# A recommendation tower on one core: a group's second fold on GpSimd, and the embedding lookups spread one to a step over three buffers

**Profiler page.** The page is one execution under the profiler, slowest core; times in us unless marked ns, Lnnn a source line. Parts: engine busy times, 40 slices in busy tenths (PEclk is TensorE's granted clock), DMA queues, the critical chain, the costliest instruction groups (busy, mean ns, idle before and its releaser), DMA issues.

```text
span 1770.4 us, 27152 instructions
## 1 busy us (share of the span) xinstructions
PE 1703.8 (96%) x6935; PEld 1286.5 (73%) x6935; DVE 1547.5 (87%) x4024; ACT 1481.2 (84%) x5364; POOL 1365.0 (77%) x1091
## 2 busy tenths in 40 slices
PE   0799999999999999999999999999999999999998
PEld 0577777777777777777777777777777777777776
DVE  2488898998999899998989989899898889989895
ACT  2588888888888888888988898888888888888885
POOL 7499967988688976889679886898768998666650
PEclk9999999999999999999999999999999999999999
DMA  4222211221121221122112211212212221211100
GB/s 102 75 72 63 65 72 60 64 76 60 60 75 61 63 72 67 59 71 73 57 66 76 61 62 72 67 59 73 69 60 66 75 58 64 73 59 59 71 1 1
DMA packets 78480, 113.18 MB, mean 64 GB/s; under 512 B 8802, under 2 KB 30626, under 8 KB 78323
## 3 DMA queue, kind: packets, MB, share of 16 engines
q1 hardware_dynamic: 70131, 107.23, 17.0%
q0 software_dynamic: 8192, 4.21, 2.3%
HBM read 103.16 MB, written 8.26 MB: 63 GB/s over the span
## 4 chain that ended last, share of the span: by engine, by line
PE 72%; DVE 11%; ACT 6%; issue 6%; POOL 5%; DMA 0%; DVEq 0%; POOLq 0%; ACTq 0%
PE g_ps L737 20%; PE g_ps L738 20%; PE g_ps L739 20%; PE c_ps L722 10%; DVE run L567 7%; DVE run L575 4%; ACT scaled L437 3%; ACT g_ps L446 2%; POOL emb L330 2%; POOL z L351 1%; POOL scaled L344 1%; PE c_ps L715 1%; POOL z_far L356 0%; ACT xe L408 0%; POOL scaled L338 0%
## 5 line engine op out<-in xcount | busy, mean ns | idle before, releaser
L737 PE MATMUL g_ps<-w_hi,p_hi 128*128 128x512 f32 x2048 | 915.3, 447 | 12.9 <-DVE run L575 8.4
L437 ACT ACTIVATE scaled<-g_ps,emb 128x128 f32<-128x128 f32 x3072 | 886.6, 416 | 47.5 <-PE g_ps L739 44.4
L739 PE MATMUL g_ps<-w_hi,p_lo 128*128 128x512 f32 x2048 | 802.6, 392 | 0.0
L738 PE MATMUL g_ps<-w_lo,p_hi 128*128 128x512 f32 x2048 | 801.9, 392 | 0.0
L446 ACT ACTIVATE g_ps<-g_ps,emb 128x128 f32<-128x128 f32 x2048 | 590.4, 386 | 166.4 <-PE g_ps L739 166.1
L567 DVE SCALAR_TENSOR_TENSOR run<-g_ps,emb,run 128x128 f32<-128x128 f32 x2048 | 575.9, 343 | 56.0 <-PE g_ps L739 19.3
L737 PEld LDWEIGHTS g_ps<-w_hi,p_hi 128*128 128x128 f32 x2048 | 385.0, 188 | 179.4 <-issue 57.5
L344 POOL TENSOR_TENSOR scaled<-scaled 128x512 f32<-128x512 f32 x256 | 342.3, 1337 | 203.2 <-ACT scaled L437 185.1
L738 PEld LDWEIGHTS g_ps<-w_lo,p_hi 128*128 128x128 f32 x2048 | 385.5, 188 | 129.3 <-issue 60.8
L739 PEld LDWEIGHTS g_ps<-w_hi,p_lo 128*128 128x128 f32 x2048 | 384.5, 188 | 84.2
L575 DVE TENSOR_TENSOR run<-g_ps,run 128x512 f32<-128x512 f32 x512 | 352.4, 688 | 102.5 <-ACT g_ps L446 80.5
(11 more groups left out here) (107 smaller groups left out, 435.7 us busy)
## 6 DMA issues: line engine op xcount, KB each, us to landing
z<-x_rows SPq DMA_DIRECT2D x252, 256.0 KB
x_here<-x_rows SPq DMA_DIRECT2D x63, 256.0 KB
z_far<-x_rows SPq DMA_DIRECT2D x63, 192.0 KB
x_rows<-xt SPq DMA_DIRECT2D x126, 64.0 KB
emb<-tbl,ids_sb POOLq DMA_INDIRECT x256
z<-W_top SPq DMA_DIRECT2D x2, 512.0 KB, 5.5
z<-w_a SPq DMA_DIRECT2D x1, 256.0 KB, 2.5
z<-w_b SPq DMA_DIRECT2D x1, 192.0 KB, 2.6
```

The lines of the kernel that those rows point to most:

```text
L437: last = act.activation(scaled[:, step % SCALED_BUFS, (at * HPB + j) * N2:(at * HPB + j + 1) * N2], ring(step, slot)[:, j * N2:(j + 1) * N ...
L737: pe.matmul(to, hi, w_hi, start=True, stop=False)
L738: pe.matmul(to, hi, w_lo, start=False, stop=False)
L739: pe.matmul(to, lo, w_hi, start=False, stop=True).then_inc(ready, 1)
```

**Old kernel.**

| What | Value |
| --- | --- |
| time, median of 3 | 1772.38 us |
| the profiled execution: its time, its span | 1772.17 us, 1770.4 us |
| TensorE busy | 1703.8 us, 96% of the span |
| VectorE busy | 1547.5 us, 87% |
| ScalarE busy | 1481.2 us, 84% |
| GpSimd busy | 1365.0 us, 77% |
| mean granted TensorE clock | 0.999 |

**Computes.**

```python
e = jnp.stack([tbl_0[ids[:, 0]], ..., tbl_31[ids[:, 31]]], axis=1)     # 1024 x 32 x 32
x0 = prev = e
for W in (filter_0, filter_1):          # 1 x 1024 x 128 and 1 x 4096 x 128
    z = jnp.einsum('bhd,bmd->bhmd', x0, prev)
    cur = relu(jnp.einsum('bpd,pn->bnd', z.reshape(b, h * m, d), W[0]))
    prev = cur
    outs.append(cur)
z = jnp.sum(jnp.concatenate(outs, axis=1), axis=-1)                      # 1024 x 256
h = jnp.concatenate([z, dense_ctx], axis=1)
h = jnp.maximum(h @ W_top1 + b_top1, 0.0)                                # 272 -> 512
h = jnp.maximum(h @ W_top2 + b_top2, 0.0)                                # 512 -> 256
y = h @ W_top3
```

**Patch.** The rows get a third buffer. The lookups of a tile are placed one to a step over the 32 steps that end at the same step as before (the second tile's over 24 steps, from the first step of the run-in on). The semaphore of the lookups is split by the parity of the tile, and a buffer is waited for when a fourth tile comes round. The second fold of groups 0 to 62 moves from slot 21 of VectorE to GpSimd, in the second step of the next group; the fold of the last group stays on VectorE. The column sums are `sum1` and `sum2`, kept tile by tile as before; no line of theirs is in the diff.

```diff
-LOOKUP_STEPS = (PER_TILE - 3) * STEPS
+EMB_BUFS = 3
+LAST_LOOKUP = (PER_TILE - 3) * STEPS - 1
+LOOKUPS = {}
+for tile in range(1, TILES):
+    for field in range(FIELDS):
+        at = (tile - 1) * PER_TILE * STEPS + LAST_LOOKUP - (FIELDS - 1 - field)
+        if tile == 1:
+            at = -STEPS + (LAST_LOOKUP + STEPS) * field // (FIELDS - 1)
+        LOOKUPS.setdefault(at, []).append((tile, field))
...
-JOIN_SLOT = [5, 21, 29]
+JOIN_SLOT = [5, None, 29]
+SECOND_FOLD_BLOCK = 1
...
-        emb = sb("emb", [P, 2, FIELDS, DIM])
+        emb = sb("emb", [P, EMB_BUFS, FIELDS, DIM])
...
-        gathered = sem("gathered")
+        gathered = [sem("gathered_even"), sem("gathered_odd")]
...
+            def fold_runs(g):
+                runs = run[:, g % 2, :, :, :]
+                pool.wait_ge(runs_halved, g + 1)
+                pool.tensor_tensor(runs[:, :, 0, :], runs[:, :, 0, :], runs[:, :, 1, :], ALU.add)\
+                    .then_inc(layer2_ready, 1)
...
-                    if more and gt == 0 and c == 0:
+                    if g >= 1 and c == SECOND_FOLD_BLOCK:
+                        fold_runs(g - 1)
+                    for tile, field in LOOKUPS.get(g * STEPS + c, []):
...
-                        if tile == 0:
+                        if tile == 1 and field == 0:
                             pool.wait_ge(dense_t, 2)
                             pool.wait_ge(first_x_a, 3)
                             pool.wait_ge(first_x_v, 3)
-                        else:
-                            pool.wait_ge(ga_scaled, g * STEPS * A_BANKS)
-                            pool.wait_ge(added, g * STEPS * ACC_OPS)
-                    if more:
-                        start = FIELDS * (gt * STEPS + c) // LOOKUP_STEPS
-                        end = FIELDS * (gt * STEPS + c + 1) // LOOKUP_STEPS
-                        for field in range(start, min(end, FIELDS)):
-                            gather(tile + 1, field)
+                        if tile >= EMB_BUFS and field == 0:
+                            groups = (tile - EMB_BUFS + 1) * PER_TILE
+                            pool.wait_ge(ga_scaled, groups * STEPS * A_BANKS)
+                            pool.wait_ge(added, groups * STEPS * ACC_OPS)
+                        gather(tile, field)
...
                 if stage == 1:
+
                     dve.wait_ge(runs_halved, g + 1)
+                    dve.wait_ge(layer2_ready, g)
```

More of the change, by code:

```diff
@@ L164, in dlrm_tower @@
         h1 = [z[:, 0, :, :],
-              emb[:, :, :, :].rearrange("p t f d -> p (t f d)").rearrange("p (o b) -> p o b", b=HALF)]
+              emb[:, 0:2, :, :].rearrange("p t f d -> p (t f d)").rearrange("p (o b) -> p o b", b=HALF)]
         h1_hi, h1_lo = ([w[:, a * 4 * HALF:(a + 1) * 4 * HALF].rearrange("p (o b) -> p o b", b=HALF) for a in range(2)]
@@ L256, in scalar_of @@
             d, tile = step % DIM, step // DIM
-            return emb[:, tile % 2, slot * HPB + j, d:d + 1]
+            return emb[:, tile % EMB_BUFS, slot * HPB + j, d:d + 1]
         def ring(step, slot):
@@ L330, in gather @@
                 pool.indirect_dma_start(
-                    out=emb[:, tile % 2, field, :], out_offset=None, in_=tables[field],
+                    out=emb[:, tile % EMB_BUFS, field, :], out_offset=None, in_=tables[field],
                     in_offset=bass.IndirectOffsetOnAxis(ap=ids_sb[:, tile, field:field + 1].bitcast(U32), axis=0),
-                ).then_inc(gathered, 16)
+                ).then_inc(gathered[tile % 2], 16)
             def add_first(step):
@@ L365, in _ @@
                 gather(0, field)
-            pool.wait_ge(gathered, FIELDS * 16)
+            pool.wait_ge(gathered[0], FIELDS * 16)
             for steps in (slice(STEPS, 2 * STEPS), slice(2 * STEPS, DIM)):
@@ L369, in _ @@
             for g in range(-1, GROUPS):
-                tile, gt = max(g, 0) // PER_TILE, g % PER_TILE
-                more = g >= 0 and tile + 1 < TILES
                 for c in range(STEPS):
@@ L404, in copy_xe @@
             def copy_xe(tile):
-                act.wait_ge(gathered, (tile + 1) * FIELDS * 16)
+                act.wait_ge(gathered[tile % 2], (tile // 2 + 1) * FIELDS * 16)
                 act.wait_ge(xt_made, tile * PER_TILE - 1)
                 for steps in (slice(0, STEPS), slice(STEPS, DIM)):
-                    act.activation(xe[:, steps, :], emb[:, tile % 2, :, steps].rearrange("p f d -> p d f"), ACT.Copy)\
+                    act.activation(xe[:, steps, :], emb[:, tile % EMB_BUFS, :, steps].rearrange("p f d -> p d f"), ACT.Copy)\
                         .then_inc(xe_ready, 1)
@@ L497, in copy_first @@
                     .then_inc(first_x_a, 1)
-            act.wait_ge(gathered, FIELDS * 16)
+            act.wait_ge(gathered[0], FIELDS * 16)
             copy_first(0)
@@ L671, in _ @@
             dve.wait_ge(dense_t, 2)
-            dve.wait_ge(gathered, FIELDS * 16)
+            dve.wait_ge(gathered[0], FIELDS * 16)
             dve.tensor_copy(emb[:, 1, 0:FIELDS // 2, 0:STEPS], emb[:, 0, 0:FIELDS // 2, 0:STEPS]).then_inc(rows_wrapped, 1)
```

**Predicted.** TensorE was taken to bound the kernel from about 60 us on, with only the delays by other engines to win back. 1772.4 - 12 (delay recovered) + 1 (later start) = 1761 us, range 1751 to 1771.

**After the run.** The edit saved 0.6% of the run time.

The kernel after took 1762.05 us (median of 4 executions, 1759.38 to 1764.29), the kernel before 1772.49 us (4 executions, 1771.2 to 1773.96). The ratio is 0.994, with a 95% interval of 0.9923 to 0.9957: about 10.4 us less. The profiled execution of after is the longest of its four (1764.29 us, span 1762.5), so its trace has to account for 1770.4 - 1762.5 = 7.9 us only.

The account below looks back on a forecast made before the run.

Parts of the forecast that it names:

- The size: Over 59 groups of the stream, half to two thirds of 21.5 us of TensorE delay comes back: 12 us.
- The bound: TensorE bounds the kernel from about 60 us on; undisturbed, a group's far matmul recurs after 25.78 us.
- Both engines gain slack: Per group, VectorE loses about 1.1 us of fold; GpSimd in lookup groups goes from 25.6 to 23.7 us.
- VectorE is relieved: 63 of 64 second folds leave VectorE, about 1.1 us of 25.78 a group, so it frees PSUM banks less late.
- The late scaled sums should mostly vanish: With slack on both engines, GpSimd's sums of scaled rows should mostly stop coming late; no separate size given.
- The hold-offs that the prediction feared: The fold, now on GpSimd, can still block VectorE's two remaining joins by up to 1.3 us each.
- The slower end: Scaled sums 0.2 us late in each of 64 groups, held-off joins eating VectorE's gain: about 1784 us; slower by over 0.2%: 0.07.
- The start: A lookup now stands ahead of group 1's products, for which TensorE waits: about 1 us back.

**Why the prediction was right, and where its reasons were not.**

**Main cause, stated outright.** The kernel before was held up because VectorE and GpSimd hold each other off in SBUF, and by the traces the change saves its 10 us because their operations meet at less costly moments. Such an operation of VectorE, one that reads and writes SBUF only, waits for a GpSimd operation (mostly for up to 1.3 us, at most 1.8); VectorE then frees a PSUM bank late, and TensorE, which otherwise needs 25.77 us a group, stands still. There are four of them in a group: three joins (the first fold, the second fold, the addition to the column sum) and the low part of the far product. With the joins reading one input from PSUM, which ends their waits and removes no operation, the kernel before fell from about 1772 to 1763.9 us, and the kernel with only the lookups moved from 1817.0 to 1764.5 us (in both, 0.2 us stay in every group, which I put down to the new joins themselves, without a run that shows it). That this is also what the change itself does is read from the traces; the kernel after was not run with such joins. By the means of the trace, the four kinds took some 63 us more than they need alone in the kernel before, 50 in the one after, and 160 with the lookups moved alone (busy time, less 1.22 us for each first join, 0.42 for the third join of a tile's first group, and 0.68 for every other one). GpSimd was held too: for the same sums, products and lookups it took 1376 us before and 1332 after. These sums don't put the kernels in order by themselves. VectorE's was 58 us with the fold left out, which took 1777.1 us, and 21 with the fold moved alone, which took 1791.6 with GpSimd overfull: it matters where a hold-off falls. In five middle tiles of the kernel before, one group each took 27.1 to 28.4 us, with 3.2 to 3.9 us of VectorE's hold-offs in it.

**The size: right.** 1761 us was predicted and 1762.05 measured. Between the far matmuls of groups 4 and 63 (one such matmul a group, so 59 groups) 12 us were expected and 10.5 came, of the 21.5 that lay there. The 12 was a share (half to two thirds) taken of those 21.5 and not added up from waits, so that it came this close is partly luck.

**The bound: right.** TensorE's distance between equal matmuls, 25.78 us undisturbed against a mean of 26.14 over the 59 groups, told how much could be won at all. Its busy share of 96% didn't.

**"Both engines gain slack": half wrong.** The prediction treated the fold's 1.1 us off VectorE and the thinner lookups on GpSimd as two gains that add up. Neither is a gain alone. With the fold moved alone the kernel took 1791.6 us, 18.6 more than before: GpSimd then had 1.6 lookups a step and the fold, most lookup groups took about 27.3 us with GpSimd waiting for no other engine, and ScalarE waited 59.0 us for its far product. With the lookups moved alone it took 1817.0 us, 44 more: three of VectorE's operations were held in most groups. Together they gave minus 10.4, where the sum of the parts is plus 63. The fold needs the room that the thinner lookups make, and the thinner lookups, now in every group, need the fold gone from the place where it is held.

**"VectorE is relieved": wrong as a cause.** With the fold left out entirely, the kernel took 1777.1 us, 4 more than before: the two other joins were held more (1.64 and 1.02 us at a mean, against 1.44 and 0.77), in the groups with lookups. The 0.68 us that an undisturbed fold takes is the shortest of its 64 in the trace of before.

**"The late scaled sums should mostly vanish": the wrong wait.** VectorE waited for GpSimd's scaled sums only once, 5.7 us at the start, in both traces. What came late from GpSimd was another thing, the far product, for which ScalarE waited ten times in the kernel before, 15.3 us in all, and once in the one after, 0.4 us. Eight of these waits, 1.4 to 2.65 us each, lie in the first and the seventh tile, and the eight groups that follow them lost 7 of the 21.5 us. In the tiles between there was no such wait: in two lookup groups (52.9 us) GpSimd waited 1.0 us for ScalarE, so it was nearly full but not late. With the joins reading PSUM, which also frees GpSimd from being held, lookup groups ran like all others. So GpSimd cost the old kernel time by holding VectorE and, in those eight groups, perhaps by being held and late itself; no run tells the two apart there.

**The hold-offs that the prediction feared are there.** It warned that the remaining joins can be held by up to 1.3 us each; the longest was 1.78. In one group of after the first join took 2.50 us for 1.22, the third before it 1.67 for 0.68, and TensorE lost 1.6 us. The 11.5 us that are left over those 59 groups lie in groups such as this, some of which had no lookups before (their mean went from 25.96 to 26.09 us). That all of them are hold-offs was read from the trace and not tried by a run of its own. The slower end, 1784 us with every group late by 0.2 us (64 x 0.2 on 1772.4 gives 1785), did not come about, but the run with the lookups alone shows how near it was: the same mechanism made that kernel 1817.

**The start: right, too small.** About 1 us back was expected for the lookup ahead of group 1's products; from the far matmul of group 0 to that of group 4 it took 1.9 us more. Without that lookup the distance from group 0 to group 1 fell from 27.1 back to 25.7 us, but the second tile's lookups, then denser, took the time back (1763.1 us). That the far matmul of group 0 came 2.2 us later in the profiled execution is not the change's: with the fold moved alone, and the same start as before, it came as late (at 55.74 us, against 55.81 in after and 53.61 in before).

**What to carry to other kernels.**

Before an operation goes from VectorE to GpSimd, or work on GpSimd is spread thinner, list VectorE's operations with all operands in SBUF and see in the timeline what GpSimd runs at their start: in a periodic schedule each meeting repeats every round. An operand in PSUM takes such an operation out of the collision without making it shorter (1.22 and 0.69 us with it, 1.22 and 0.68 undisturbed without). Measure the parts of a compound change singly only to learn, not to choose: here both parts were slower alone (1791.6 and 1817.0 us) and faster together (1762.05).

**What the runs showed of the hardware.**

That hold-offs can settle into a fixed pattern was unexpected: with the lookups alone 50 of 59 intervals were over 26.1 us, 32 of them within 0.1 us of 27.15, and behind the last lookups the intervals fell to 25.94 and 25.78 at once. GpSimd's operations are held in the same way: its second sum at 1072.07 us of after, started while the 2.50 us join was still running, took 1.79 us in place of 1.29. A tensor-with-constant operation on 128x512 float32 in SBUF (the third join of a tile's first group) took 0.42 us on VectorE where it was never held (with the fold moved alone), less than the 0.68 us of the two-input form, and up to 1.6 us where it was (in after). A lookup under way doesn't hold such an operation by itself: in the kernel before, 14 of VectorE's operations with all data in SBUF began during a lookup with another lookup behind it, and all took their time alone; of eight with a sum or product right behind the lookup seven were held, the longest for 1.78 us.
